# Second layer: probabilities times values ahead of the score products of each step

## What was changed

In TensorE's program alone, `pv1(g, c)` is issued at the start of step (g, c), ahead of the four pairs of score products, instead of behind them and the transposes. The products themselves, their waits and the programs of the other engines are the same.

```diff
                         q = qm_turn(g, c)
+                        pv1(g, c)
                         for j in range(GQ):
                             if nxt[0] < NQ1:
                                 k_scores(*nxt, j)
                             if q:
                                 q_scores(q[0], q[1], q[2] + j)
                         if x_turn(g, c):
                             stack_T(x_turn(g, c))
-                        pv1(g, c)
                         if (g, c) in Y_AT:
                             y_part(*Y_AT[g, c])
```

## The program it belongs to

```python
# layer 2 attention: 32 heads of 16, 8 key/value heads, causal
q = (xn @ Wq).reshape(b, t, 32, 16).transpose(0, 2, 1, 3)
k = (xn @ Wk).reshape(b, t, 8, 16).transpose(0, 2, 1, 3)
v = (xn @ Wv).reshape(b, t, 8, 16).transpose(0, 2, 1, 3)
q, k = rope(q), rope(k)
scores = einsum('bhqd,bhkd->bhqk', q, repeat(k, 4)) / sqrt(16)
scores = where(causal, finfo.min, scores)
attn = softmax(scores)
ctx = einsum('bhqk,bhkd->bhqd', attn, repeat(v, 4))
s = ctx.reshape(b, t, 512) @ Wo
x = x + s * silu(ffn(xn))
```

## Baseline

| | before |
|---|---|
| median of 3 runs | 3501.71 us |
| the profiled execution's own time | 3497.69 us |
| its span | 3496.0 us |
| PE busy in the span | 3340.6 us (96%) |
| ACT / DVE / POOL busy | 2353.8 / 2264.2 / 1339.0 us |
| 3180 to 3480 us: PE / ACT / DVE busy | 274.56 / 195.04 / 209.83 of 300 us |
| 1485 to 1793 us: PE / ACT / DVE busy | 275.38 / 197.09 / 201.78 of 308 us |
| granted TensorE clock in these two stretches | 0.94 and 0.96 |

### Profiler output for the unedited kernel

One profiled execution on the slowest core, in us unless ns is written; L12 is line 12 of the kernel. 1 busy time (PEld: TensorE's weight loads), 2 busy tenths in 40 slices (PEclk: granted clock), 3 DMA queues, 4 the chain that ended last, 5 costly groups with the idle time before them and its releaser, 6 DMA issues.

```text
span 3496.0 us, 57407 instructions
## 1 busy us (share of the span) xinstructions
PE 3340.6 (96%) x21024; PEld 2756.1 (79%) x21024; DVE 2264.2 (65%) x4823; ACT 2353.8 (67%) x4350; POOL 1339.0 (38%) x1509
## 2 busy tenths in 40 slices
PE   5899999999999999999889999999999999999998
PEld 3799999999999998644358999999999999985443
DVE  3666656666666677788456666666666656777883
ACT  2577767767777775177626777777777777733774
POOL 4544333434333324334145343434334333432331
PEclk8999999999999999799989999999999999997999
DMA  4211110101111120100022111111111111200001
GB/s 160 74 30 37 34 37 22 49 20 46 31 31 37 31 97 4 37 15 17 20 73 79 25 43 25 46 25 37 37 31 37 31 37 25 91 4 15 16 16 45
DMA packets 76025, 137.03 MB, mean 39 GB/s; under 512 B 14338, under 2 KB 14852, under 8 KB 75236
## 3 DMA queue, kind: packets, MB, share of 16 engines
q1 hardware_dynamic: 73380, 128.11, 13.3%
q10 hardware_dynamic: 2368, 5.24, 0.4%
HBM read 76.29 MB, written 9.83 MB: 25 GB/s over the span
## 4 chain that ended last, share of the span: by engine, by line
PE 84%; ACT 5%; DVE 4%; issue 3%; POOL 2%; DMA 1%; POOLq 0%; DVEq 0%; SPq 0%; ACTq 0%
PE psum L242 20%; PE psum L244 20%; PE psum L243 20%; PE psum L940 11%; PE psum L1092 4%; PE psum L1070 3%; ACT p L1379 3%; PE psum L1051 2%; PE psum L1061 1%; PE psum L1105 1%; DVE nm L1715 1%; DVE junk L1712 1%; POOL xn L629 0%; DVE xn L1542 0%; DMA pr_x<-in_x 0%
## 5 line engine op out<-in xcount | busy, mean ns | idle before, releaser
L1577 DVE TENSOR_TENSOR pT_lo<-psum,pT_hi 128x512 fp32r<-128x512 f32 (+1 forms) x1024 | 591.2, 619 | 488.5 <-ACT pT_hi L1302 480.6
L1294 ACT ACTIVATE probs<-probs,stat 128x896 f32<-128x896 f32 x512 | 535.8, 1046 | 212.4 <-DVE stat L1569 211.4
L1288 ACT ACTIVATE probs<-psum,stat 128x896 f32<-128x896 f32 x512 | 518.7, 1013 | 99.8 <-DVE stat L1563 99.5
L1563 DVE TENSOR_REDUCE stat<-psum 128x1 f32<-128x896 f32 x512 | 558.8, 1091 | 17.6
L1302 ACT ACTIVATE pT_hi<-psum 128x512 fp32r<-128x512 f32 (+1 forms) x1024 | 500.2, 544 | 65.6 <-PE psum L940 60.4
L242 PE MATMUL psum<-pT_hi,v_lo 128*128 128x256 f32 x1792 | 500.3, 279 | 8.8 <-issue 8.8
L244 PE MATMUL psum<-pT_hi,v_hi 128*128 128x256 f32 x1792 | 499.9, 279 | 0.0
L243 PE MATMUL psum<-pT_lo,v_hi 128*128 128x256 f32 x1792 | 499.0, 278 | 0.0
L622 POOL TENSOR_TENSOR qT_lo<-q_f,qT_hi 128x512 fp32r<-128x512 f32 x128 | 166.2, 1298 | 858.8 <-ACT qT_hi L1218 858.8
L940 PE MATMUL psum<-ident,probs 128*128 128x128 f32 x3584 | 475.3, 273 | 0.3
L242 PE MATMUL psum<-kT_hi,qT_lo 128*128 128x512 f32 (+1 forms) x1024 | 416.6, 407 | 11.8 <-DVE xn L1548 4.1
(11 more groups left out here) (227 smaller groups left out, 7003.7 us busy)
## 6 DMA issues: line engine op xcount, KB each, us to landing
swp<-raw SPq DMA_DIRECT2D x320, 128.0 KB, 2.4
w_st<-in_wq SPq DMA_DIRECT2D x64, 256.0 KB, 2.7
w_st<-in_wo SPq DMA_DIRECT2D x64, 256.0 KB, 2.7
pr_x<-in_x SPq DMA_DIRECT2D x1, 4096.0 KB, 13.8
xn<-in_x ACTq DMA_DIRECT2D x2, 2048.0 KB, 9.4
w_st<-in_wk SPq DMA_DIRECT2D x16, 256.0 KB, 2.6
w_st<-in_wv SPq DMA_DIRECT2D x16, 256.0 KB, 2.6
g_scratch<-xn SPq DMA_DIRECT2D x2, 2048.0 KB, 7.6
```

The costliest lines, as they stand in the source:

```text
L1288: act.activation(probs[:, t % 3, :], psum[:, 2 * (t % 2):2 * (t % 2) + 2, :] .rearrange("p a n -> p (a n)")[:, 0:KEYS], ACT.Exp, bias=stat ...
L1294: act.activation(probs[:, t % 3, :], probs[:, t % 3, :], ACT.Copy, scale=stat[:, 2, t % 4:t % 4 + 1])\
L1563: dve.tensor_reduce(stat[:, 0, t % 4:t % 4 + 1], psum[:, 2 * (t % 2):2 * (t % 2) + 2, :] .rearrange("p a n -> p (a n)")[:, 0:KEYS], AX.X, ...
L1577: dve.tensor_tensor(pT_lo[dst], psum[:, TA + k, 0:n * P].rearrange("p (k n) -> p k n", k=n), pT_hi[dst].bitcast(F), ALU.subtract).then_inc ...
```

## Expected

TensorE's order was taken to set the attention's pace, ScalarE close behind. Seams of 30 x 1.1 = 33 us, and perhaps 2 us for first products and late masks, gave 3536 us, slower by 1.0%, range 3519 to 3552.

## Timing with the edit

Change in run time: +2.4%.

The changed kernel takes 3586.03 us (median of 4 runs, 3576.52 to 3588.13), against 3503.88 us before (median of 4): ratio 1.0236, 95% interval 1.0224 to 1.0248, slower by 83 us by the ratio (the medians are 82 us apart). The forecast was 3536 us.

The account below looks back on a forecast made before the run.

Parts of the forecast that it names:

- The seam, as predicted: Second layer's attention, between halves sharing bank Y1: TensorE waits for ScalarE's copy, 1.1 us net at 30 seams, 33 us.
- A rotation: Attention's steady state: same transposes, products and score products, only the probabilities-values product is now the next step's; no work removed.
- the prediction allowed 2 us for such things: Attention: a first product in each batch and a late mask here and there may add 2 us.
- The way it might have ended faster: Attention: most Exp waits, 2 x 21.4 us, go and outweigh half-size standing, 30 x 0.65; about 3480 us; chance of faster 0.04.

## Looking back

### Why the prediction was wrong

The prediction had the direction, the place and the first link right, and named less than half of the loss: 33 us at the seams, of 83 us measured.

**The main cause.** The attention accumulates each half in one PSUM bank. With the product of probabilities and values first in its step, the first product of the next half comes right behind the step in which ScalarE still has to do its Exps and then empty that bank. TensorE stands there, at 30 seams, 37.7 us in all, and the clock falls with it: the mean granted clock in the attention went from 0.98 and 0.99 in the two batches to 0.93 and 0.87. Putting only the two steps behind seams back took 3586.03 to 3533.41 us; moving only those two to the front, in the order of before, took 3503.88 to 3555.87 us. By the ratios both say 56 of the 83 us. The Trainium skill says on the page "PSUM — Partial Sum Buffer", section "Engine vs sequencer instructions", that matmuls start and complete in program order; the trace agrees, as no product behind the waiting one ran in its 1.51 us.

**The seam, as predicted: 1.1 us net each, 33 us.** The waits were 1.26 us on average (37.7 / 30), and the Exp waits shrank by 12.8 us, 0.43 us for each seam. That is 0.83 us net for each, 25 us. The mechanism was right, the term a third too large.

**"A rotation": the step that failed first.** The prediction took the order outside the seams for the old one turned by a step, with next to nothing to pay. But TensorE's waits for the copies of the transposes stand at the start of a step. The product used to lie between the transposes and that wait and covered the copy; in the changed order it comes behind both. Ahead of step 6, in twelve heads, this is a stand of 0.83 us, 10.0 us in all, and masks on the diagonal that came late are 4.8 us more; the prediction allowed 2 us for such things. With the waits moved below the product the kernel took 3571.60 us, some 15 us less; with the seams put back as well, the same move took 3533.41 to 3527.06 us, which lies within the intervals. So these stands cost at most some 15 us.

**The clock: a missing term, and the largest.** The prediction counted waits and took every product at its old duration. In the attention TensorE's busy time grew by 40.2 us for the same products, as much as the waiting (39.7 us); four products 512 wide took 1.93 us at half the clock, against 1.07. Part of this is a clock that came back late: in the second batch it stayed at 0.50 for the first 32 us, where it had been back after 4 us; what keeps it down there was not separated. That the standing brings the clock down was tested by letting TensorE do useless products there: it then did more, the granted clock was 0.98 in both batches of the profiled execution, and the kernel took 3567.16 us, about 20 us less (19 by the medians, 21 by the ratios). On the page "TensorE: Matmul & The Clock Gate", section "A second HAM failure mode: psum-queue depth-cycling", the Trainium skill tells of a bf16 kernel in which short idle spells between groups of matmuls made the clock swing between its two levels; the trace agrees, with stretches of 10 us at 1.00 (from 3320 us) and at 0.50 (from 3340 us) and no wait between products longer than 1.51 us there.

**What the seams leave.** With the seams put back and the waits below the product, every added stand was gone (47.2 us beside the busy time, against 48.0 before), and still the kernel took 3527.06 us, with 28 us more of busy time than before. There the products of steps 3 and 11 no longer lay between two groups of score products paced by Exps, and the clock was 0.55 just behind the gap. With these two put back as well it took 3509.01 us, at 0.98 and 0.97. So how the products were spread in the old order was worth about 15 us (1.0065 to 1.0021) by itself. Which property of that stretch lowers the clock was not separated, and the last 0.21% is not explained: TensorE is busy 13 us longer there than before.

**The way it might have ended faster,** ScalarE catching up while TensorE stands, needed the spared Exp waits to outweigh the standing. They were 12.8 us against 37.7.

### What to carry to other kernels

When an order is turned, go through each wait that stands between the pieces, and ask which work covered it before and which does now; a shared accumulator and a wait at the head of a step are where cover is lost. On a TensorE that is kept full, stands can cost the clock besides themselves: here 40 us more of waiting came with 40 us of slower products, so price the two apart, from the durations at each level. And look at where ready work lies between groups that are paced by another engine: here its place alone was worth some 15 us.

### What the runs showed of the hardware

With stands of at most 1.51 us, two to three for each head, the mean granted clock of the attention went from 0.98 and 0.99 to 0.93 and 0.87. Standing is not the whole of it: with the waits back at what they were before (47.2 us beside the busy time, against 48.0) but the products in other places, the clock was 0.94 and 0.95. The clock also differs between executions of one kernel, and the time with it: with only the seams moved, 3543.5 us at a clock of 0.971 over the span and 3571.6 us at 0.959. And with 37 us of additional products the changed kernel was faster by about 20 us.
